# Cross-attention and a 16-expert FFN on one core: batch 0's chain in token halves, batch 1's division and gates moved between the experts

**Trace summary.** One profiled execution on the slowest core, in us unless ns is written; L12 is line 12 of the kernel. 1 busy time (PEld: TensorE's weight loads), 2 busy tenths in 40 slices (PEclk: granted clock), 3 DMA queues, 4 the chain that ended last, 5 costly groups with the idle time before them and its releaser, 6 DMA issues. The chain is left out here.

```text
span 122.9 us, 1520 instructions
## 1 busy us (share of the span) xinstructions
PE 109.6 (89%) x446; PEld 66.4 (54%) x446; DVE 95.1 (77%) x211; ACT 54.4 (44%) x90; POOL 42.2 (34%) x69
## 2 busy tenths in 40 slices
PE   6878798938996899599979999999999999999990
PEld 2353232614844655467745764666766757667640
DVE  0594939767299947978999985788798887887882
ACT  4136651013182762598994596253342242242310
POOL 1245557796999300799990000000120000000000
PEclk9999999996899999999999999999999999999999
DMA  4679930000000199534202067243335441000002
GB/s 95 230 217 342 347 126 0 5 3 0 0 3 0 35 260 270 133 113 135 88 8 85 11 206 207 101 115 129 103 93 176 157 131 40 0 0 0 0 0 85
DMA packets 8552, 12.44 MB, mean 101 GB/s; under 512 B 1073, under 2 KB 3905, under 8 KB 8545
## 3 DMA queue, kind: packets, MB, share of 16 engines
q1 hardware_dynamic: 8256, 12.05, 32.0%
q10 hardware_dynamic: 288, 0.32, 0.8%
HBM read 11.77 MB, written 0.59 MB: 101 GB/s over the span
## 5 line engine op out<-in xcount | busy, mean ns | idle before, releaser
L959 PE MATMUL bank<-xh,w1h 128*128 128x512 f32 x64 | 35.0, 547 | 1.3 <-DVE bt L563 1.3
L733 ACT ACTIVATE ge<-bank,b_sb 128x512 f32<-128x512 f32 x32 | 21.7, 686 | 31.9 <-PE bank L963 31.7
L999 PE MATMUL bank<-sg,w_sb 128*128 128x512 f32 x62 | 31.5, 595 | 0.8 <-DVE sg L590 0.8
L960 PE MATMUL bank<-xh,w1l 128*128 128x512 f32 x64 | 25.5, 399 | 0.0
L963 PE MATMUL bank<-xlo,w1h 128*128 128x512 f32 x64 | 25.5, 398 | 0.0
L590 DVE SCALAR_TENSOR_TENSOR sg<-ge,pg 128x512 f32<-128x512 f32 x31 | 22.4, 721 | 0.6
L563 DVE TENSOR_SCALAR bt<-bank,b1p 128x512 f32<-128x512 f32 x25 | 18.7, 747 | 5.3 <-PE bank L963 5.3
L959 PEld LDWEIGHTS bank<-xh,w1h 128*128 128x128 f32 x64 | 12.2, 191 | 9.9 <-issue 4.4
L960 PEld LDWEIGHTS bank<-xh,w1l 128*128 128x128 f32 x64 | 12.2, 191 | 6.6 <-issue 5.0
L580 DVE SCALAR_TENSOR_TENSOR pg<-bt,gates 128x512 f32<-128x512 f32 x23 | 15.7, 684 | 0.0
L999 PEld LDWEIGHTS bank<-sg,w_sb 128*128 128x128 f32 x62 | 11.5, 189 | 5.4 <-issue 1.7
(11 more groups left out here) (110 smaller groups left out, 124.2 us busy)
## 6 DMA issues: line engine op xcount, KB each, us to landing
gates<-gate_rows SPq DMA_DIRECT2D x29, 256.0 KB, 3.3
w_sb<-in_w SPq DMA_DIRECT2D x4, 512.0 KB, 5.6
w_sb<-in_w SPq DMA_DIRECT2D x4, 256.0 KB, 6.0
x_sb<-in_x SPq DMA_DIRECT2D x2, 256.0 KB, 3.9
out<-o_sb SPq DMA_DIRECT2D x1, 256.0 KB, 3.5
out<-o_sb SPq DMA_DIRECT2D x2, 128.0 KB, 1.8
cx<-in_ctx ACTq DMA_DIRECT2D x1, 160.0 KB, 3.8
pk<-in_first ACTq DMA_DIRECT2D x1, 148.5 KB, 4.4
```

The source lines that it names most:

```text
L733: nc.scalar.activation(ge[n % NS][:], HA[n % 2][:], ACT.Gelu_apprx_sigmoid, bias=b1_sb[:, n % E:n % E + 1]).then_inc(ge_made, 1)
L959: nc.tensor.matmul(dst[:], high, xh[:, b], start=True, stop=False)
L960: nc.tensor.matmul(dst[:], low, xh[:, b], start=False, stop=False)
L999: nc.tensor.matmul(ACC[b][:], w2_sb[:, e], sg[n % NS][:], start=False, stop=last, skip_group_check=True).then_inc(down_done, 1)
```

**Starting point.**

- median of 3 runs: 125.45 us (124.65 to 125.81)
- the profiled execution: 124.69 us, span 122.9 us
- busy: PE 109.6, DVE 95.1, ACT 54.4, POOL 42.2 us
- PE on the chain that ended last: 42% of the span
- ACT activation of a step: 686 ns, 32 times
- DVE `sg` / `bt` / `pg` of a step: 721 / 747 / 684 ns
- PE warm-up matmuls: 40, 12.5 us

**Reference program.**

```python
# x: (2, 512, 128), ctx: (2, 32, 96); 16 heads of 8; 16 experts of width 128, 4 chosen per token
x = x + xattn(layernorm(x), ctx)                  # softmax over 32 keys, then Wo
h0 = layernorm(x)
xn = h0 * rsqrt(mean(h0 * h0) + EPS) * norm_scale
vals, idx = top_k(xn @ wg + bg, 4)
gate_full = scatter(softmax(vals), idx)           # (tokens, 16)
h = einsum('th,ehd->etd', xn, w1) + b1
a, b = minimum(h[..., ::2], 7.0), clip(h[..., 1::2], -7.0, 7.0)
s = a * sigmoid(1.702 * a) * (b + 1.0)
y = einsum('eti,eih->eth', s, w2) + b2
out = x + h0 + einsum('eth,te->th', y, gate_full)
```

**Patch.** Batch 0's division, Wo, residual, moments, renormalisation, transposes, and high and low parts are done in two halves of 256 tokens (`NORM_STEPS[0]`, `NORM_STEPS[1]`), each half with its own bank; batch 1's remain whole (`NORM_STEPS[2]`). `divide` loses its first part to `invert`, `residual` is split into `residual`, `moments_2` and `variances_2`, and `choose` loses its last part to `find`. GpSimd spreads maximum 1 in place of VectorE; maxima 4 and 5 go ahead of batch 0's division, 6 and 7 behind its choice. ScalarE makes the high parts of the first eight experts' w1. Batch 1's parts are moved between other steps on all four engines.

```diff
-ON_SCALAR = (2, 4, 5, 7, 9, 11, 13)
+ON_SCALAR = (2, 3, 4, 5, 6, 9, 10, 13)
-        WO = [bank[4], bank[6]]
-        XNT = [bank[5], bank[1]]
-        LGP = [bank[7], bank[6]]
+        WO = [[bank[4], bank[2]], [bank[6], bank[6]]]
+        XNT = [[bank[5], bank[3]], [bank[1], bank[1]]]
+        LGP = [bank[4], bank[6]]
-        HA = bank[4:6]
+        HA = [bank[5], bank[4]]
...
 # GpSimd
             def split(e):
-                nc.gpsimd.tensor_copy(w1_of(w1h, e), w1_of(w1_sb, e)).then_inc(w1h_made, 1)
-                pool.wait_ge(w1h_made, e + 1)
+                if e < 2 * Q:
+                    pool.wait_ge(first_w1h, e + 1)
+                else:
+                    nc.gpsimd.tensor_copy(w1_of(w1h, e), w1_of(w1_sb, e)).then_inc(w1h_made, 1)
+                    pool.wait_ge(w1h_made, e - 2 * Q + 1)
...
             spread_maximum(0)
+            spread_maximum(1)
             spread_maximum(2)
+            spread_maximum(4)
+            spread_maximum(5)
             pool.wait_ge(rows_in, 32)
             add_bias(0)
-            spread_maximum(4)
             add_bias(1)
-            spread_maximum(5)
...
+            power_12(0)
+            power_12(1)
             split(0)
-            power_12(0)
-            spread_maximum(6)
             split(1)
-            spread_maximum(7)
-            split(2)
-            split(3)
+            for n in range(6, 2 * G):
+                spread_maximum(n)
+            for e in range(2, Q):
+                split(e)
             power_1(0)
             for e in range(Q, 9):
                 split(e)
-            power_12(1)
+            power_12(2)
...
 # VectorE
-            maximum(0)
-            maximum(1)
-            spread_maximum(1)
-            maximum(2)
-            maximum(3)
+            for n in range(G):
+                maximum(n)
             spread_maximum(3)
             maximum(4)
+            maximum(5)
+            invert(0)
             divide(0)
-            maximum(5)
-            residual(0)
-            maximum(6)
+            divide(1)
+            for i in range(2):
+                residual(i)
+                moments_2(i)
+                variances_2(i)
             renormalise(0)
-            maximum(7)
+            renormalise(1)
             low_part(0)
+            low_part(1)
             dve.wait_ge(rows_in, 32)
             choose(0)
+            maximum(6)
+            maximum(7)
+            find(0)
             dve.wait_ge(b1p_made, 1)
             upper(0)
             weigh(0)
             upper(1)
             gated(0)
             product(0)
-            divide(1)
             gated(1)
             step(2)
-            residual(1)
-            for n in range(3, 6):
-                step(n)
-            low_part(1)
+            invert(1)
+            step(3)
+            divide(2)
+            step(4)
+            step(5)
+            residual(2)
             step(6)
-            choose(1)
+            moments_2(2)
+            variances_2(2)
             step(7)
             step(8)
+            step(9)
+            low_part(2)
+            step(10)
+            step(11)
+            choose(1)
+            step(12)
+            find(1)
+            step(13)
             weigh(1)
...
 # ScalarE
+            def first_split(e):
+                if e % Q == 0:
+                    act.wait_ge(w1_in[e // Q], 16)
+                nc.scalar.copy(w1_of(w1h, e), w1_of(w1_sb, e)).then_inc(first_w1h, 1)
...
+            for n in range(1, G):
                 exponential(n)
+            exponential(4)
+            exponential(5)
+            for e in range(2 * Q):
+                first_split(e)
             high_part(0)
+            high_part(1)
+            choice(0)
             exponential(6)
             exponential(7)
-            choice(0)
...
             gates(0)
-            step(2)
-            step(3)
+            for n in range(2, 7):
+                step(n)
             bases(0)
-            step(4)
+            step(7)
             renormalise_1()
-            step(5)
-            high_part(1)
-            step(6)
-            step(7)
+            step(8)
+            step(9)
+            high_part(2)
+            step(10)
+            base_out(0)
+            step(11)
             nc.scalar.preload_act_table(ACT.Exp)
             choice(1)
             nc.scalar.preload_act_table(ACT.Gelu_apprx_sigmoid)
-            step(8)
-            step(9)
-            base_out(0)
-            step(10)
+            for n in range(12, 14):
+                step(n)
             gates(1)
-            step(11)
+            step(14)
             bases(1)
-            for n in range(12, 16):
-                step(n)
+            step(15)
             base_out(1)
...
 # TensorE
-            warm_up(2, 5)
             shift(4)
-            warm_up(4, 5)
+            shift(5)
             combine(0)
-            warm_up(13, 5)
-            shift(5)
+            combine(1)
+            pe.wait_ge(pr_made, G)
+            warm_up(5, 5)
             transpose_xn(0)
-            shift(6)
-            pe.wait_ge(oT_made, 1)
-            warm_up(3, 3)
+            pe.wait_ge(oT_made, 2)
+            transpose_xn(1)
             odd_half(0)
             logits(0)
-            shift(7)
+            logits(1)
             even_half(0)
             up(1)
+            shift(6)
+            shift(7)
...
             up(3)
-            combine(1)
             bias_term(0)
             down(0)
             spread_gates(2)
             up(4)
             down(1)
-            for n in range(5, 7):
+            up(5)
+            down(2)
+            combine(2)
+            for n in range(6, 9):
                 up(n)
                 down(n - 3)
-            transpose_xn(1)
-            up(7)
-            down(4)
-            logits(1)
-            up(8)
-            down(5)
             up(9)
             down(6)
+            transpose_xn(2)
             transpose_base(0)
             up(10)
             down(7)
-            transpose_gates(1)
-            for n in range(11, 14):
+            up(11)
+            down(8)
+            logits(2)
+            for n in range(12, 16):
                 up(n)
                 down(n - 3)
+            transpose_gates(1)
             transpose_base(1)
+            up(16)
+            down(13)
             bias_term(1)
-            for n in range(14, STEPS):
+            for n in range(17, STEPS):
                 up(n)
                 down(n - 3)
```

More of the change, by code:

```diff
@@ L252, in build @@
         gb_psum = sem("gb_psum")
-        w1h_made = sem("w1h_made"); w1l_made = sem("w1l_made")
+        first_w1h = sem("first_w1h"); w1h_made = sem("w1h_made"); w1l_made = sem("w1l_made")
         hb_psum = sem("hb_psum"); ha_psum = sem("ha_psum")
@@ L347, in split, with power_12 @@
                     pool.wait_ge(w1_in[e // Q], 16)
-                nc.gpsimd.tensor_copy(w1_of(w1h, e), w1_of(w1_sb, e)).then_inc(w1h_made, 1)
-                pool.wait_ge(w1h_made, e + 1)
+                if e < 2 * Q:
[3 more added lines that the diff above has]
+                    pool.wait_ge(w1h_made, e - 2 * Q + 1)
                 nc.gpsimd.tensor_tensor(w1_of(w1l, e), w1_of(w1_sb, e), w1_of(w1h, e).bitcast(FP32),
                                         ALU.subtract).then_inc(w1l_made, 1)
-            def power_12(b):
-                pool.wait_ge(v2b_made, b + 1)
-                nc.gpsimd.tensor_tensor(r12[:, b], v2b[:, b], half[:], ALU.pow).then_inc(r12_made, 1)
+            def power_12(i):
+                b, lo, hi = NORM_STEPS[i]
+                pool.wait_ge(v2b_made, i + 1)
+                nc.gpsimd.tensor_tensor(r12[:, b, lo:hi], v2b[:, b, lo:hi], half[:, 0:hi - lo],
+                                        ALU.pow).then_inc(r12_made, 1)
             def power_1(b):
@@ L400, in _ @@
                 split(e)
-            power_12(1)
-            pool.wait_ge(r12_made, B)
+            power_12(2)
+            pool.wait_ge(r12_made, len(NORM_STEPS))
             nc.gpsimd.tensor_tensor(mr12[:], mv2[:, 1, :, 0], r12[:, 1], ALU.mult).then_inc(mr12_made, 1)
@@ L468, in spread_maximum, with invert @@
                                         ALU.mult).then_inc(mxd_dve, 1)
-            def divide(b):
+            def invert(b):
                 dve.wait_ge(den_psum, b + 1)
@@ L476, in divide @@
                 dve.wait_ge(rc_made, b + 1)
-                nc.vector.transpose(rs[:].rearrange("p (n t) -> p n t", t=SQ),
-                                    rc[:].unsqueeze(3).to_broadcast([P, NB, HG, HD])).then_inc(rs_made, 1)
-                dve.wait_ge(rs_made, b + 1)
+            def divide(i):
+                b, lo, hi = NORM_STEPS[i]
+                cols, blocks = slice(lo * P, hi * P), slice(lo * P // SQ, hi * P // SQ)
+                nc.vector.transpose(rs[:, cols].rearrange("p (n t) -> p n t", t=SQ),
+                                    rc[:, blocks].unsqueeze(3).to_broadcast([P, (hi - lo) * P // SQ, HG, HD])
```

(160 more changed lines are left out.)

**After the run.** New time over old: 1.0298, so slower.

The changed kernel takes 129.07 us in the median (128.64 to 133.1, 4 runs) against 125.16 us of the kernel before: ratio 1.0298, 95% interval 1.0217 to 1.0379. It is slower. The profiled execution took 128.67 us with a span of 126.9 us.

A forecast was written before the change was run, and what follows sets the result against it. TensorE was taken as the bound from 68 to 118 us, held before expert 2 by batch 0's VectorE and GpSimd chain. Sum: 125.45 - 2.2 - 2.6 + 3.1 = 123.75 us; predicted 123.8 us, range 121.9 to 126.0.

The forecast's parts named there:

- TensorE, busy throughout from 68 us on, is worth what it is brought forward: From 68 to 118 us TensorE is busy throughout; the change is worth how much earlier it finishes the first sixteen experts.
- batch 1's order loses nothing on the way and saves 2.6 us between experts 2 and 16: Between experts 2 and 16, spreading VectorE's batch 1 work and using ScalarE removes 2.6 us of some 4 us TensorE idling.
- a stall of 3.1 us between gate and base transposes: At batch 1's adjacent gate and base transposes, TensorE waits 3.1 us for ScalarE's copy, activation, bases and the hand-offs.
- expert 2 starts 2.2 us earlier, with about half of the gain given back by the maxima moved behind the choice: Before expert 2, batch 0's shortened VectorE and GpSimd chain gains 2.2 us net; added waits return about half.
- The other side that was named: Fewer warm-ups lower the clock through experts 0, 1 and batch 1's denominators; stall undiminished: 126.8 us; over 1% slower 0.18.

**Why the prediction was wrong.**

Forecast were 123.8 us (range 121.9 to 126.0) and a gain; measured are 129.07 us and a loss of 3%. The main cause: the change put two waits into TensorE's program between experts 2 and 18, 2.6 us for expert 9's low weights and 2.8 us for batch 1's bases, and 1.8 us of half clock behind the second. With both taken away by two moved blocks the stretch from the start of expert 2 to that of expert 18 shrank from 50.25 to 44.12 us (45.92 in the kernel before), and the kernel took 122.26 us where the kernel before took 124.9 on the same chip (ratio 0.9898, 0.9757 to 1.0039): the loss is gone, a gain isn't shown beyond its interval.

- **Forecast: TensorE, busy throughout from 68 us on, is worth what it is brought forward.** Right. Both kernels take 2.26 us from `down` to `down` in the steady stretch, and the 3.98 us between their spans are made before expert 18.
- **Forecast: batch 1's order loses nothing on the way and saves 2.6 us between experts 2 and 16.** This is the step that failed most. I priced the moved work on VectorE and didn't follow who else waits for it. GpSimd's program has batch 1's power between the splits of experts 8 and 9; with the moments moved from 49.5 to 56.0 us it stood idle for 14.68 us, and expert 9 waited 2.6 us. Moving three splits ahead of the power took the wait away, and the stretch from expert 2 to expert 18 fell by 2.79 us, 2.52 of them ahead of batch 1's gate transposes. The saving itself is there: without the two waits the stretch is 44.12 us against 45.92 before, 1.8 us where 2.6 were forecast. The idle time that it was to come from, given as some 4 us, was misread: by the waits and windows of the kernel before it is 2.9 us, as 1.0 us of the 4 lies ahead of expert 2.
- **Forecast: a stall of 3.1 us between gate and base transposes.** Right in mechanism, and in its first part in size: 2.8 us. Missing was the clock. TensorE was busy for about 1.0 of 4 us there, and the granted clock fell to 0.50, so expert 16, `down(13)` and the bias term took 5.08 us where 3.3 us is their price at the full clock. With the wait filled by warm-up matmuls the clock stayed at 1.00 and the same work took 3.49 us. The term should have been 2.8 + 1.8 = 4.6 us.
- **Forecast: expert 2 starts 2.2 us earlier, with about half of the gain given back by the maxima moved behind the choice.** Mis-sized: 0.35 us. The choice began 3.02 us earlier, the gate was ready 1.06 us earlier (maxima 6 and 7 took 1.30 us of VectorE in between, and a cast took 0.8 us more than before), and TensorE came out of batch 1's values only at 38 us. From 27.5 to 34.5 us the chain that ended last runs through TensorE, and the granted clock is 0.50 from 28.2 to 35.0 us; in the kernel before it was 0.50 from 28.5 to 31.9 us. The sum had no term for that. How much of the missing 1.85 us is the clock and how much the order behind the choice is not shown.
- **The other side that was named (seventeen fewer warm-up matmuls leave a lower clock through experts 0 and 1 and batch 1's denominators, 126.8 us).** The low clock through experts 0 and 1 was there. With 12 more warm-up matmuls the clock stayed at 1.00 through both in the profiled execution, but was 0.50 from 35 to 38 us, over the denominators and values; expert 2 started at 39.27 us, and the kernel took 129.02 us. So adding them alone gained nothing. The loss is made behind expert 2, and of the two waits there this rival has only the stall between gate and base transposes.

In sum, by the profiled executions: 0.35 us gained ahead of expert 2, 1.8 us gained by the moved work behind it, as the kernel without the two waits shows, and 6.13 us lost to the waits and the clock: 3.98 us slower.

What stays open: the distribution of the early half-clock stretch. Expert 2 started between 38.41 and 40.90 us in executions that differ in nothing ahead of it, and the wait of 2.6 us was followed by a low clock in two of four profiled executions that had it (1.6 us each) and not in the other two. Those two took 128.11 and 130.51 us and are among the slower ones of their kernels, so how often it happens is not known. Single medians of these kernels carry that scatter, which is why the sizes above are distances in a trace.

**What to carry to other kernels.**

When work is moved later on one engine, look up every engine that waits for its result and read what stands behind that wait in that engine's program: the block behind is delayed too, even where it needs nothing of it. A wait of two or three microseconds on a TensorE-bound path should be priced with two terms, the wait itself and the work right behind it at the lower clock; here the second term came in some executions and not in others. And two neighbours in TensorE's program that are joined by a chain on another engine (here copy, activation and bases) need other matmuls between them.

**What the runs showed of the hardware.**

A wait of TensorE of 2.8 us was followed by half the granted clock and cost another 1.8 us in the changed kernel. The clock fell behind this wait in all three profiled executions that had it unfilled, to 0.50 in a 2 us window each. It doesn't follow every wait: behind the one of 2.6 us the clock stayed at 1.00 in the changed kernel and fell to 0.50 in the same place in two variants.

Warm-up matmuls ahead of a stretch did not protect it from a hole in it: with 12 more of them the clock held from 28 to 34 us, then fell to 0.50 from 36 to 38 us behind waits of 1.3 and 0.8 us.

VectorE's small cast of batch 0's indices (128x16) took 0.97 us in the changed kernel and its five variants, where GpSimd's spreads of the maxima ran beside it, and ended within 0.05 us of their end each time; in the kernel before, with no spread beside it, it took 0.17 us. What holds it up was not tested.
